# Weight preparation merged into the first normalisation, and the recurrence's first rows made by GpSimd during the first attention

**Trace summary.** How to read it: one execution, slowest core, us unless ns; L and a number is a source line. 1 busy time by engine, 2 the same in 40 slices (tenths; PEclk the granted TensorE clock), 3 DMA queues, 4 the chain that set the end, 5 groups by cost and what they waited for, 6 DMA issues and landing times. The chain is left out here.

```text
span 1445.7 us, 27917 instructions
## 1 busy us (share of the span) xinstructions
PE 1303.1 (90%) x7739; PEld 796.2 (55%) x7739; DVE 1285.7 (89%) x2277; ACT 1130.1 (78%) x1768; POOL 812.2 (56%) x1046
## 2 busy tenths in 40 slices
PE   5588999999996999999999997899999999898895
PEld 4433444444442888888888885344444444333564
DVE  5789999999997999999999998689999999965753
ACT  5566776777774999999999996688787778767873
POOL 4156455455554999999999997113323333216554
PEclk9799999999997999999999999899999999999998
DMA  7044555555436996000000000355555555204330
GB/s 260 1 146 171 182 191 184 203 176 201 177 113 208 334 335 186 0 0 0 0 0 0 0 0 1 117 204 185 193 196 186 199 185 193 87 2 133 97 92 29
DMA packets 65742, 186.76 MB, mean 129 GB/s; under 512 B 4463, under 2 KB 47479, under 8 KB 49178
## 3 DMA queue, kind: packets, MB, share of 16 engines
q1 hardware_dynamic: 62682, 179.74, 36.4%
q0 software_dynamic: 3008, 6.37, 1.3%
HBM read 145.51 MB, written 41.49 MB: 129 GB/s over the span
## 5 line engine op out<-in xcount | busy, mean ns | idle before, releaser
L960 PEld LDWEIGHTS r_p_y<-w_ffn,r_z_t 128*128 128x128 f32 x1920 | 253.9, 193 | 6.4
L960 PE MATMUL r_p_y<-w_ffn,r_z_t 128*128 128x128 f32 x1920 | 253.9, 275 | 0.0
L1171 POOL TENSOR_TENSOR r_stat<-r_stat,minus_half 128x4 f32<-128x4 f32 x240 | 242.2, 1009 | 18.8
L566 POOL TENSOR_TENSOR b_lo<-b_prob,b_hi 128x1024 f16<-128x1024 f32 x32 | 80.0, 2499 | 252.1 <-ACT b_hi L537 252.1
L628 DVE SCALAR_TENSOR_TENSOR b_prob<-b_adj,b_prob 128x1024 f32<-128x1024 int32 x128 | 188.0, 1472 | 25.5 <-ACT b_prob L530 25.3
L628 DVE SCALAR_TENSOR_TENSOR a_prob<-a_adj,a_prob 128x1024 f32<-128x1024 int32 x128 | 187.0, 1462 | 17.9 <-ACT a_prob L530 17.9
L530 ACT ACTIVATE b_prob<-b_p_s,shift,g_unit 128x1024 f32<-128x1024 f32 x128 | 154.1, 1204 | 53.1 <-PE b_p_s L462 52.9
L530 ACT ACTIVATE a_prob<-a_p_s 128x1024 f32<-128x1024 f32 x128 | 131.1, 1024 | 72.6 <-PE a_p_s L462 72.6
L1096 DVE BATCH_NORM_STATS2 r_parts<-r_z 128x6 f32<-128x256 f32 x480 | 181.4, 419 | 1.3 <-ACT r_z L1028 1.3
L566 POOL TENSOR_TENSOR a_lo<-a_prob,a_hi 128x1024 f16<-128x1024 f32 x32 | 82.6, 2580 | 173.3 <-ACT a_hi L537 173.3
L1089 DVE SCALAR_TENSOR_TENSOR r_h<-r_tanh,r_p_y 128x512 f32<-128x512 f32 x240 | 163.9, 683 | 4.6 <-ACT r_tanh L1024 0.7
(11 more groups left out here) (287 smaller groups left out, 3011.6 us busy)
## 6 DMA issues: line engine op xcount, KB each, us to landing
a_adj<-in_adj_t SPq DMA_DIRECT2D x64, 1024.0 KB, 4.8
b_adj<-in_adj_t SPq DMA_DIRECT2D x64, 1024.0 KB, 4.8
sorted_rows<-blank SPq DMA_DIRECT2D x7, 4160.0 KB
x_got<-sorted_rows SPq DMA_DIRECT2D x46, 130.0 KB
sorted_rows<-blank SPq DMA_DIRECT2D x1, 4290.0 KB
x_rows<-in_x SPq DMA_DIRECT2D x4, 512.0 KB, 6.3
wd_raw<-in_wd SPq DMA_DIRECT2D x1, 2048.0 KB
late<-in_late SPq DMA_DIRECT2D x1, 756.0 KB
```

The lines of the kernel that those rows point to most:

```text
L566: nc.gpsimd.tensor_tensor(lo[POOL_STEP][:], prob[POOL_STEP][:], hi[POOL_STEP][:], ALU.subtract).then_inc(s["lo_pool_ready"], 1)
L960: last = nc.tensor.matmul(out[:, D * t:D * t + D], z_t[g % R][:, P * t:P * t + P], k.w_ffn[:], start=False, stop=(t == TPC - 1), skip_grou ...
L1171: nc.gpsimd.tensor_tensor(stat[g][:, 1, :], stat[g][:, 0, :], k.minus_half[:], ALU.pow)\
```

**Starting point.**

| what | before |
|---|---|
| time, median of 3 (lowest to highest) | 1444.6 us (1444.59 to 1444.98) |
| the profiled execution: its own time, and its span | 1447.59 us, 1445.7 us |
| PE, DVE, ACT, POOL busy in the span | 90%, 89%, 78%, 56% |
| 30 to 60 us (normalisation): PE, DVE, ACT busy, of 30 us | 16.37, 22.00, 21.94 us |
| 60 to 80 us: mean granted PE clock | 0.55 |
| 140 to 500 us (mostly the first attention): PE, DVE, POOL busy, of 360 us | 334.31, 339.77, 197.16 us |
| 600 to 900 us (recurrence): DVE, ACT, POOL busy, of 300 us | 293.13, 286.25, 268.31 us |
| the recurrence's first input tiles normalised by DVE from | 447.74 us |
| inversion of chunk 7's variance on POOL (three operations), first attention | 445.64 to 447.21 us |

**Reference program.**

```python
x = x + gnn0(layernorm(x), adj)      # cosine attention, 4096 nodes x 128 features
x = x + ffn0(layernorm(x))           # 30 steps of the recurrence below
x = x + gnn1(layernorm(x), adj)      # softmax attention with q, k, v, then elu
x = x + moe(layernorm(x))            # 8 experts, top 1, hidden width 512

def gnn0(f, adj):
    att = softmax(where(adj > 0, unit(f @ Wk.T) @ unit(f @ Wq.T).T, -9e15))
    return 0.5 * (att @ f) + 0.5 * f # rows without a neighbour keep f
def step(h):                         # ffn0
    h = h + 0.01 * tanh(h)
    h = layernorm(h * sigmoid(h), ln_w, ln_b)
    return h @ W.T + b
```

**Change tried.**

`prepare_weights` is gone as a block. Its operations become methods of `Weights`, called from slots of `normalise_a`, which is unrolled; some move to other engines (the scaling of the FFN weights to POOL, copies from PSUM to ACT), and the expert weights are loaded earlier. The class `FirstRows` holds the finish of the first attention's chunks: after it, POOL subtracts the mean and multiplies by the inverse deviation (`begin`), for chunk `c-1` at the end of chunk `c`. The recurrence takes its first 8 inputs from that tensor in SBUF: `start`, DVE's normalisations and the identity products are gone. Chunk 7 is finished inside the recurrence's first step, in pieces between DVE's items. The biases of the experts are split on 8 partitions instead of one, ScalarE's tables are asked for ahead of time in two places, and the adjacency buffers are shared by both attentions.

```diff
...
+    def vector_large(self, dve):
+
+        k, s, nc = self.k, self.s, self.k.nc
+        dve.wait_ge(k.wd_in, 16)
+        nc.vector.tensor_reduce(self.own[:, 1:2], k.wd[:].rearrange("p c e d -> p (c e d)"), AX.X, ALU.max,
+                                apply_absolute_value=True).then_inc(s["owned"], 1)
+        dve.wait_ge(s["iotas"], 1)
+        nc.vector.tensor_scalar(k.before_row[:], k.before_row[:], 0.0, None, ALU.is_gt)
+        nc.vector.tensor_scalar(k.upto[:], k.upto[:], 0.0, None, ALU.is_ge)
+
+    def vector_small(self, dve):
+        k, s, nc = self.k, self.s, self.k.nc
+        dve.wait_ge(k.late_in, 16 * LATE_PARTS)
+        nc.vector.tensor_reduce(self.own[:, 2:3], k.wg[:], AX.X, ALU.max, apply_absolute_value=True).then_inc(s["owned"], 1)
+        nc.vector.tensor_reduce(self.own[:, 3:4], k.w1[:], AX.X, ALU.max, apply_absolute_value=True).then_inc(s["owned"], 1)
+        nc.vector.tensor_scalar(self.bound[:, 1, :], k.b1[:], -1.0, None, ALU.mult).then_inc(s["bounds"], 1)
+        dve.wait_ge(s["bounds"], 1)
+        nc.vector.tensor_tensor(self.bound[:, 1, :], self.bound[:, 1, :], k.b1[:], ALU.max).then_inc(s["bounds"], 1)
...
+    def vector_bias(self, dve):
...
+        k, s, nc, row = self.k, self.s, self.k.nc, self.row
...
+        dve.wait_ge(s["staged"], 1)
+        dve.wait_ge(s["bias"], 1)
+        nc.vector.tensor_tensor(row[:, 0, :], row[:, 2, :], k.b_ffn[0:1, :], ALU.add).then_inc(s["bias"], 1)
+        dve.wait_ge(s["bias"], 2)
+        nc.vector.tensor_copy(k.bias_ffn[0:1], wide(0)).then_inc(s["bias"], 1)
+        dve.wait_ge(s["bias"], 3)
+        nc.vector.tensor_tensor(row[:, 1, :], row[:, 0, :], k.bias_ffn[0:1, 0, :], ALU.subtract).then_inc(s["bias"], 1)
+        dve.wait_ge(s["bias"], 4)
+        nc.vector.tensor_copy(k.bias_ffn[32:33], wide(1))
+        nc.vector.tensor_copy(k.bias_mid[:], row[:, 1, :]).then_inc(s["bias"], 1)
+        dve.wait_ge(s["bias"], 5)
+        nc.vector.tensor_tensor(row[:, 2, :], row[:, 1, :], k.bias_mid[:], ALU.subtract).then_inc(s["bias"], 1)
+        dve.wait_ge(s["bias"], 6)
+        nc.vector.tensor_copy(k.bias_ffn[64:65], wide(2))
...
+    def vector_scales(self, dve):
+        k, s, nc = self.k, self.s, self.k.nc
+        dve.wait_ge(s["m_rooted"], 1)
...
+        dve.wait_ge(s["g_scale"], 1)
+        nc.vector.reciprocal(k.g_scale[:], k.g_unit[:]).then_inc(s["g_scale"], 1)
+        dve.wait_ge(s["e_scale"], 1)
+        nc.vector.reciprocal(k.e_scale[:], k.e_unit[:]).then_inc(s["e_scale"], 1)
+        nc.vector.tensor_scalar(k.e_back[:], k.e_unit[:, 1:3], k.e_unit[:, 0:1], None, ALU.mult)
+        dve.wait_ge(s["g_scale"], 2)
+        nc.vector.tensor_scalar(k.m_g[:], self.m_raw[:], k.g_scale[:, 0:1], None, ALU.mult)
+        nc.vector.tensor_scalar(k.g_limit[:], k.g_scale[:], k.g_scale[:, 0:1], S_MAX ** 2 / D / 1.01, ALU.mult, ALU.mult)
...
+    def scalar_first(self, act):
+
+        k, s, nc = self.k, self.s, self.k.nc
+        act.wait_ge(s["first"], 1)
+        nc.scalar.activation(self.m_raw[:], self.p_qk, ACT.Copy, scale=D ** -0.5).then_inc(s["m_ready"], 1)
+        nc.scalar.activation(k.w_ffn[:], self.p_w, ACT.Copy, scale=D ** 0.5)
+        nc.scalar.activation(self.bound[:, 0, :], self.p_b, ACT.Sqrt, scale=float(D)).then_inc(s["rooted"], 1)
+        nc.scalar.copy(self.row[:, 2, :], self.p_bias).then_inc(s["staged"], 1)
+        act.wait_ge(s["m_ready"], 1)
+        nc.scalar.activation(self.m_square[:], self.m_raw[:], ACT.Square, accum_out=self.m_length[:, 0:1])\
+            .then_inc(s["m_squared"], 1)
+
+    def scalar_second(self, act):
+        k, s, nc = self.k, self.s, self.k.nc
+        act.wait_ge(s["second"], 1)
+        nc.scalar.activation(self.m_length[:, 1:2], self.p_len, ACT.Sqrt, scale=float(D + 1)).then_inc(s["m_rooted"], 1)
+        nc.scalar.copy(k.wv_aug[:, 0:D], self.p_v)
+        nc.scalar.copy(k.wv_aug[:, D:D + 1], k.unaug[:, D:D + 1])
+
+    def tensor_first(self, pe):
+        k, s, nc = self.k, self.s, self.k.nc
+        pe.wait_ge(k.late_in, 16 * LATE_PARTS)
+        nc.tensor.matmul(self.p_qk[:, 0:D], k.wq1[:], k.wk1[:], start=True, stop=True)
+        nc.tensor.matmul(self.p_qk[:, D:D + 1], k.wk1[:], k.bq1[:], start=True, stop=True)
+        pe.wait_ge(s["scaled"], 1)
+        nc.tensor.matmul(self.p_w, k.center[:], self.scaled[:], start=True, stop=True)
+        nc.tensor.matmul(self.p_bias, k.lnb[:], k.w_ffn_t[:], start=True, stop=True)
+        pe.wait_ge(s["squared"], 1)
+        for c in range(HC):
+            last = nc.tensor.matmul(self.p_b[:, c:c + 1], self.square[:, P * c:P * c + P], k.ones[:, 0:1], start=True,
+                                    stop=True)
+        last.then_inc(s["first"], 1)
+
+    def tensor_second(self, pe):
+        k, s, nc = self.k, self.s, self.k.nc
+        pe.wait_ge(s["staged"], 1)
+        nc.tensor.matmul(self.p_v, k.unaug_t[:], k.wv1_t[:], start=True, stop=False)
+        nc.tensor.matmul(self.p_v, k.last_row[0:1, :], k.bv1[0:1, :], start=False, stop=True)
+        pe.wait_ge(s["m_squared"], 1)
+        nc.tensor.matmul(self.p_len, k.ones[:], self.m_length[:, 0:1], start=True, stop=True).then_inc(s["second"], 1)
...
+    def gpsimd_scaled(self, pool):
+        k, s, nc = self.k, self.s, self.k.nc
+        pool.wait_ge(k.late_in, 16 * LATE_PARTS)
+        nc.gpsimd.tensor_tensor(self.scaled[:], k.w_ffn_t[:], k.lnw[:, 0:1].broadcast_to([P, D]), ALU.mult)\
+            .then_inc(s["scaled"], 1)
...
+    def gpsimd_all(self, pool):
+        k, s, nc = self.k, self.s, self.k.nc
+        pool.wait_ge(s["owned"], 4)
+        nc.gpsimd.partition_all_reduce(self.every[:], self.own[:], P, bass.bass_isa.ReduceOp.max)\
+            .then_inc(s["all_ready"], 1)
...
-            for i in range(X_PARTS):
+
+            def rows(i):
                 part = slice(T // X_PARTS * i, T // X_PARTS * (i + 1))
                 sp.dma_start(k.x[:, part, :], x[:, part, :]).then_inc(x_in[i], 16)
-                if i == 0:
-                    sp.dma_start(k.early[:], io["early"]).then_inc(early_in, 16)
-            for to, of in ((k.late[:], io["late"]), (k.rows[:], io["rows"]), (k.wd[:], io["wd"])):
+
+            rows(0)
+            sp.dma_start(k.early[:], io["early"]).then_inc(early_in, 16)
+            rows(1)
+            sp.dma_start(k.wd[:], io["wd"]).then_inc(k.wd_in, 16)
+            for to, of in ((k.late[:], io["late"]), (k.rows[:], io["rows"])):
                 sp.dma_start(to, of).then_inc(k.late_in, 16)
-            sp.dma_start(k.bd[0:1, :], io["bd"].rearrange("e d -> (e d)").unsqueeze(0)).then_inc(k.late_in, 16)
+            sp.dma_start(k.bd[:], io["bd"]).then_inc(k.late_in, 16)
+            for i in range(2, X_PARTS):
+                rows(i)
             prefetch(k, sp, adj, adj_in)
...
                     normalise(i, b)
+                if i == 1:
+                    weights.vector_large(dve)
                 if has(i, 1):
                     scale(i - 1, 1 - b)
                 if has(i, 2):
                     lows(i - 2)
                 if has(i, -2):
                     measure(i + 2)
-                if isinstance(i, int) and i == 1:
-                    for part in range(4 // groups_per_part, X_PARTS):
-                        dve.wait_ge(x_in[part], 16)
-
-            slots(dve, 2, slot, ahead=2)
+                if i == 2:
+                    weights.vector_small(dve)
+                elif i == 5:
+                    weights.vector_bounds(dve)
+                elif i == CHUNKS:
+                    weights.vector_bias(dve)
+                    weights.vector_scales(dve)
+
+            for i in range(CHUNKS + 2):
+                slot(i, i % 2)
...
+                if i == 1:
+                    weights.gpsimd_scaled(pool)
+                elif i == CHUNKS - 2:
+                    weights.gpsimd_all(pool)
+
+            for i in range(CHUNKS):
+                slot(i, i % 2)
 
         @block.scalar
         def _(act):
+            act.wait_ge(preset, 1)
+            nc.scalar.activation(norm[:, 1, 0:1], k.eps[:, 0:1], ACT.Sqrt)
...
+                elif i == 3:
+                    weights.scalar_first(act)
+                elif i == 5:
+                    weights.scalar_second(act)
+
+            for i in range(CHUNKS + 2):
+                slot(i, i % 2)
...
                     keys_queries(i, b)
                 if has(i, 1):
                     turn(i - 1)
-
-            slots(pe, 1, slot)
...
+    def begin(self, pool, c):
+
+        k, s, nc = self.k, self.s, self.k.nc
+        invert_rows(k, self.x_stats, pool, c)
+        rows = self.start[:, ds(c, 1)].rearrange("p o t d -> p (o t) d")
+        for i in range(TPC // 2):
+            mean = k.x_stats[:, ds(TPC // 2 * c + i, 1), 1:5:3].rearrange("p o t -> p (o t)")
+            last = nc.gpsimd.tensor_tensor(rows[:, 2 * i:2 * i + 2, :], k.x[:, ds(TPC * c + 2 * i, 2), :],
+                                           mean.unsqueeze(2).broadcast_to([P, 2, D]), ALU.subtract)
```

(119 more changed lines are left out.)

299 lines of the change are left out of this document (126 added, 173 removed).

**Predicted.** It took DVE to bound the first attention (339.77 of 360 us busy) and short dependent chains to bound two joints. The terms -6 - 5.5 + 2.5 - 1 gave about -10 us: 1434.5 us, range 1429 to 1440.5.

**Effect.** Run time went down by 1.0%.

The changed kernel takes 1431.83 us (median of four executions, 1429.9 to 1431.98) against 1444.79 us (1444.59 to 1449.14) measured beside it: ratio 0.990, 95% interval 0.9886 to 0.9914, so 12.4 to 16.5 us less. Profiled and timed a second time, unaltered, in a later batch, it took 1432.71 us against 1446.92 us, ratio 0.9907 (0.9891 to 0.9924). The forecast was 1434.5 us.

The account below looks back on a forecast made before the run.

Parts of the forecast that it names:

- Merging the weights: First joint, normalisation to first attention: the 12.2 us between them go, less the insertions' costs; net about 6 us.
- The slot with the weights' first products: Normalisation: some 4 us of PE products stand in one slot and ACT waits for them; costs 3.5 us.
- The reduction of the expert weights: Normalisation: the 4.41 us reduction falls into the start, where DVE idles; costs 0.7 us.
- the chain of biases and scales: Normalisation's tail: this chain on DVE ahead of the last split costs 1.5 us.
- The handover from the attention to the recurrence: Second joint, last copy to ninth addition, 29.7 us before: ninth addition comes near 464 us, 5.5 us won.
- the wait of about 4 us for GpSimd: Second joint: everything waits about 4 us for POOL to invert and scale chunk 7.
- GpSimd's passes: First attention: POOL's added work, 17 us in all, costs DVE 2 to 3 us.
- the slope: DVE's low halves: 1392 ns in the first attention against 1213 in the second, where POOL splits no weights.
- the sum's 2.5 us more of GpSimd per chunk: First attention: POOL does about 2.5 us more work in each chunk.
- Splitting the biases on 8 partitions: First chunk of the first attention: gives back perhaps 1 us.
- The sum, -10 us: Whole kernel: -6 - 5.5 + 2.5 - 1, about -10 us.
- the first rows earn 3 us net: Second joint and first attention: 5.5 us won at the handover, 2.5 us paid back through POOL's passes.

**Why the prediction was right, and where its terms were wrong.**

The kernel became faster by 13.0 us (1444.79 to 1431.83 us) where 10 us were forecast, and the time lies inside the forecast range of 1429 to 1440.5 us. The main cause is the sum of three shorter stretches, against one longer:

- The first attention starts 7.8 us earlier (64.72 instead of 72.48 us), since the weights no longer stand as a block between it and the normalisation. With the same operations put back into a block of their own it started at 69.75 us: 5.0 us are the merging (3.3 to 5.9 over four profiles), and 2.7 us came with the other edits to the same operations, 1.8 of them in a block that takes 10.45 instead of 12.24 us. In a second pair of profiles the whole was 9.7 us.
- Chunk 0 of the first attention takes 8.0 us less (63.26 to 55.24), since GpSimd's bias operations, on 8 partitions instead of one, hold VectorE for a shorter time. With this part alone in the old kernel chunk 0 fell by 7.1 us and the time to 1439.52 us, ratio 0.9953. The other 0.9 us went with TensorE's granted clock, which was 0.50 for 3.3 us instead of 5.5 us at the start of the chunk.
- From the last copy of gathered values to the recurrence's ninth addition are 22.86 us instead of 29.71, since VectorE no longer normalises the eight first inputs there and TensorE no longer copies them. With the old start put back into the changed kernel they were 31.14 us.
- The other seven chunks together take 6.5 us more, most of them 45.35 us instead of 44.27, since GpSimd's three passes over the finished rows hold VectorE. With one pass most took 44.78 us, with none 44.27.

The steps of the prediction, one by one:

- *Merging the weights wins the 12.2 us from the normalisation's last split to the attention's first product, less 6 us by which the inserted operations lengthen the normalisation.* The mechanism was right, the size nearly: it gave 7.8. The slot with the weights' first products did cost most, as said: it and the slot before it cost 3.7 us together, partly at the lower clock. The reduction of the expert weights cost nothing that the splits show, since VectorE was waiting in any case, and the chain of biases and scales cost 0.1 us, not 1.5: it ran from 59.72 to 63.20 us, while PE transposed the last chunk and ACT cast it.
- *The handover from the attention to the recurrence is worth 5.5 us.* It gave 6.9. The order of events was right, down to the wait of about 4 us for GpSimd before the eighth addition (3.95). What was not seen: the next block doesn't start before GpSimd has ended its passes for chunk 6 (432.60 us, TensorE starting at 433.10), and with one pass instead of three there the handover was 2.0 us shorter.
- *GpSimd's passes cost VectorE 2 to 3 us in the attention.* Mis-sized, the largest error: 6.5 us. I took the slope from the means of the low halves (1392 against 1213 ns). But a mean over 96 operations hides that most take 1.21 us and a few take 2 to 3, that the masks are held too, and that both show the wait inside their length. Nor did the sum's 2.5 us more of GpSimd per chunk match the listed lengths that such a slope goes by: in the trace GpSimd's busy time rose by 5.0 us per chunk (23.40 to 28.40). About half of the passes' own time passes to the attention: 1.08 us per chunk for passes that are listed with 4.1 us (2.22 and 1.90), and with 2.2 us where VectorE doesn't hold them up (1.19 and 1.04 at the block's end).
- *Splitting the biases on 8 partitions gives perhaps 1 us.* Mis-sized the other way by the same oversight: 7.1 us with that part alone. The rows that show it stood in the trace, in GpSimd's and VectorE's lines of chunk 0 put side by side.
- *The sum, -10 us.* Two errors of 4 and 6 us had opposite signs. The total was right partly by luck. The thought that the first rows earn 3 us net (5.5 less 2.5) had both terms too small: 6.9 less 6.4 us by the traces, 8.3 less 6.4 with the handover that was measured when the part was taken out. With it taken out the time was 1434.34 us, ratio 0.9910 (0.9884 to 0.9936), not to be told from 0.990.

Of the 16.1 us that the stretches add up to in the first pair of traces, 13.0 show in the medians, and 14.2 (1446.92 less 1432.71 us) when the kernels were timed again. The recurrence (437.6 to 440.4 us in two executions of the old kernel) and the experts (176.5 to 179.7 us over both) scatter enough to account for the 3 us; that they did so in the timed executions isn't shown.

**What to carry to other kernels.**

Before work is moved onto GpSimd beside a VectorE that sets the pace, lay both engines' timelines side by side: where VectorE operations of one shape have lengths of 1.2 and of 3 us, the difference is waiting, and part of the added GpSimd time will be paid on VectorE (here about half), while long GpSimd operations on one partition are the first thing to shorten. Work in a block between two pipelines is worth its length less what it delays in the slots that it is moved to, and the chain of waits in those slots, not the idle share of an engine, says how much that is. At a block's end look for the engine that is still finishing work nobody there waits for.

**What the runs showed of the hardware.**

- VectorE operations with two inputs in SBUF and GpSimd operations took turns, a whole instruction at a time: the low half that started at 105.96 us beside a GpSimd subtraction (104.92 to 108.02) ended at 109.10, which is 1.08 us after it, about its own length, and the low half free of GpSimd took 1.21 us. This fits the Trainium skill, "SBUF — State Buffer", section "SBUF: two separate sides", which calls the shared pair of ports "an **exclusive lock**, not a bandwidth split"; the trace agrees for these shapes. The same page says in "Who interferes with whom" that a VectorE instruction with at most one SBUF input outside the two-port modes doesn't contend; the trace agrees: the copy of gathered values, whose input is in PSUM, took 0.68 us beside GpSimd's scaling (254.87 to 256.77 us) and 0.68 us without it. A cast on GpSimd with one input (108.08 to 109.99 us) still held a mask, which has two: it is listed with 2.05 us and ended at 111.08.
- GpSimd's time doesn't follow the number of elements alone: the bias subtraction of 1024 elements on one partition was listed with 3.10 us, that of the same 1024 on 8 partitions with 1.40 us, and the casts with 1.91 and 1.17 us. All of these have waits for VectorE in them.
- GpSimd's all-reduce over the partitions is listed with 0.39 us, and the next GpSimd operation, whose input ScalarE had written by 53.67 us, came 7 us later. That the reduction works on in that time is likely, but no run shows it. Timeline of the changed kernel, GpSimd:

```profile
55.45 0.39 POOL L320 PARTITION_ALL_REDUCE w_every<-w_own  x1 [5.63 <-issue]
...
62.85 1.14 POOL L462 TENSOR_TENSOR row_lo<-a_f,row_hi 128x508 f16<-128x508 f32 x1 [7.01 <-issue]
```

That operation ended at 63.99 us, 0.4 us before the last split of the normalisation did (64.40): had the reduction stood a microsecond later, this operation would probably have set the end of the block.
- The granted clock of TensorE fell to 1.2 GHz (0.50) in the middle of the normalisation, at a place that differed between executions of the same code: at 34 to 40.8 us in one profile of the changed kernel and at about 36.5 to 40 in the other, and in the kernel before in one profile not at all and in the other at about 34.8 to 38 us. The stage's end differed by 1.0 us within each of these pairs, and came 1.7 us later in a kernel that differs from the changed one only behind this stage (0.71 at 30 to 34 us and 0.79 at 42 to 50).
- The lower clock at the start of the first attention, where TensorE was busy all the time until it rose, lasted between 3.3 and 5.7 us over eight profiles; chunk 0 took 55.24 us with 3.3 us of it and 55.99 us with 4.9.
